# Ternary weights made by two engines, with the steps of the first attention tiles spread out

## The edit

The first comparison of each unit is taken out of VectorE's `ternary` and done by GpSimd in `below`, with a third buffer for ternary units; the thresholds are worked out a unit earlier in `thresholds`. Folds alternate between two pairs of banks (`fold_bank`), and ScalarE evicts a unit two steps after it, and does its relu last in a step. The attention steps get other numbers on all engines (distances that were one or two steps are now mostly two or three), tile 0's are laid differently between the units, and for later tiles `place` gives one step per unit without gaps. `ffn1` of tile 0 lags seven units instead of four, seven more units are loaded before the output weights, the matmuls of `wce_s` and `wo_s` are cut into four parts, and `GT` is made over four banks.

```diff
-LAG = 4
-LEAD0 = 26
+LAG = 7
+LEAD0 = 22
-    return (u - (NU - 8)) % 3
+    return (0, 1, 2, 11, 12)[(u - (NU - 8)) % 5]
+    tern_s = at(204800, "tern_s", [P, 2, D], BF16)
+    tern_r = at(R + 26624, "tern_r", [P, D], BF16)
+    pG = bank[1:5]
+    def tern(u):
+        return tern_r[:] if u % 3 == 2 else tern_s[:, u % 3]
+    def fold_bank(u, half):
+        return pO[half] if u % 2 == 0 else pY[half]
     def first_pos(u):
-        return u if u < 13 else u - 3 if 16 <= u < NPJ else -1
+        return u + 4 if u < 12 else u - 1 if u >= 17 else -1
     def place(i, unit_no):
-        if i == 0:
-            return unit_no - LEAD0
-        return unit_no // 3 * 2 + unit_no % 3 if unit_no % 3 < 2 else -1
+        return unit_no - LEAD0 if i == 0 else unit_no
 # SyncE: order of the first loads
+        for u in range(4):
+            load_unit(u)
         for dst, src in [(A_s[:], avec), ...
-        for u in range(4, 8):
+        for u in range(4, 11):
             load_unit(u)
         sy.dma_start(out=wo_s[:], ...
-            if u == NPJ + 9:
+            if u == NPJ + 12:
                 load_xn2T(0)
 # GpSimd
+        def below(u):
+            if u < NPJ:
+                g.wait_ge(v_sc, u // 4 + 1)
+            else:
+                g.wait_ge(v_sc, DCH + u - NPJ + 1)
+            if u >= 3:
+                g.wait_ge(p_wt, u - 2 if u < NPJ + 3 else NPJ + 2 * (u - NPJ - 2))
+            g.tensor_scalar(out=tern(u), in0=unit(u), scalar1=-1.0, scalar2=half_mean(u),
+                            op0=ALU.mult, op1=ALU.is_gt).then_inc(g_neg, 1)
+        for u in range(NU):
+            below(u)
...
 # ScalarE, attention steps: rstd1(b) 6, evict1 5, 7, 12, 14 (were 5, 6, 11, 12),
 # scan_in 10, 16 (were 9, 15), decay 12, 18 (were 10, 16), norm2 26, 27, 32, 33 (were 21, 22, 27, 28)
         for u in range(NU):
-            if u >= NPJ + LAG:
-                relu(0, u - NPJ - LAG)
-            if u:
-                evict_w(u - 1)
+            if u >= 2:
+                evict_w(u - 2)
+            attention(first_pos(u), 0)
             if u < 30:
-                abs_sum(u + 4)
+                abs_sum(u + 5)
...
+            c = u - NPJ - LAG
+            attention(place(0, c), 1)
+            if c >= 1:
+                relu(0, c - 1)
 # VectorE
-            if pos == 2:
+            if pos == 3:
                 norm1(a)
...
-            if 14 <= pos < 18:
-                residual(4 * a + pos - 14)
+            if 18 <= pos < 22:
+                residual(4 * a + pos - 18)
...
-            if 20 <= pos < 24:
-                residual(4 * b + pos - 20)
+            if 24 <= pos < 28:
+                residual(4 * b + pos - 24)
...
         def ternary(u):
...
-            ve.tensor_scalar(out=t, in0=unit(u), scalar1=-1.0, scalar2=h, op0=ALU.mult,
-                             op1=ALU.is_gt).then_inc(v_neg, 1)
+            ve.wait_ge(g_neg, u + 1)
+            ve.scalar_tensor_tensor(out=tern(u), in0=unit(u), scalar=half_mean(u), in1=tern(u),
+                                    op0=ALU.is_gt, op1=ALU.subtract).then_inc(v_tn, 1)
 # TensorE
-            if pos == 5:
+            if pos == 6:
                 transpose1(2 * a + 1)
...
-            if 13 <= pos < 17:
-                attention_out(4 * a + pos - 13)
+            if 16 <= pos < 20:
+                attention_out(4 * a + pos - 16)
...
-            if 19 <= pos < 23:
-                attention_out(4 * b + pos - 19)
+            if 22 <= pos < 26:
+                attention_out(4 * b + pos - 22)
...
-        for u in range(NU):
-            if u >= NPJ + LAG:
-                ffn1(0, u - NPJ - LAG)
-            attention(first_pos(u), 0)
-            attention(place(0, u - NPJ - LAG), 1)
-            weights(u)
+        for u in range(NU + 1):
+            if u:
+                weights(u - 1)
+            c = u - NPJ - LAG
+            if 0 <= c < HCH - LAG:
+                ffn1(0, c)
+            attention(first_pos(u), 0)
+            attention(place(0, c) if u < NU else -1, 1)
+            if 12 <= u < 16:
+                half, part = divmod(u - 12, 2)
...
```

More of the change, by code:

```diff
@@ L124, in build_nc @@
     hfj = at(R + 32544, "hfj", [P, DCH], F32)
-    hf = at(R + 32576, "hf", [P, 2], F32)
-    sfc = at(R + 32608, "sfc", [P, 2], F32)
+    hf = at(R + 32576, "hf", [P, 4], F32)
+    sfc = at(R + 32608, "sfc", [P, 4], F32)
     GT = at(184320, "GT", [P, H], BF16)
@@ L176, in unit, with half_mean @@
         k = SLOT[u]
+        if k >= 11:
+            return xa[:, k - 9]
         return xf[:, k] if k < 3 else wu_w1[:, k - 3] if k < 7 else wu_r2[:, k - 7]
+    def half_mean(u):
+        if u < NPJ:
+            return hfj[:, u // 4:u // 4 + 1]
+        return hf[:, (u - NPJ) % 4:(u - NPJ) % 4 + 1]
+    def tern(u):
+        return tern_r[:] if u % 3 == 2 else tern_s[:, u % 3]
     sem = nc.alloc_semaphore
@@ L188, in build_nc @@
     d_x2s = [sem(f"d_x2s{i}") for i in range(2)]
-    d_u = [sem(f"d_u{i}") for i in range(11)]
+    d_u = [sem(f"d_u{i}") for i in range(13)]
     d_t = sem("d_t")
@@ L192, in build_nc @@
     d_y = [sem(f"d_y{i}") for i in range(NXF)]
-    g_ms, g_id, g_v, g_gt = sem("g_ms"), sem("g_id"), sem("g_v"), sem("g_gt")
+    g_ms, g_id, g_v, g_gt, g_neg = (sem("g_ms"), sem("g_id"), sem("g_v"), sem("g_gt"),
+                                    sem("g_neg"))
     p_gt, p_woc, p_t1, p_b, p_y, p_wt = (sem("p_gt"), sem("p_woc"), sem("p_t1"),
@@ L218, in we_before @@
             return u - 1
-        if u == NPJ:
-            return NPJ
-        return NPJ + 2 * (u - 1 - NPJ) + half + 1
+        if u < NPJ + 2:
+            return NPJ - 1 + half
+        return NPJ + 2 * (u - 2 - NPJ) + half + 1
+    def fold_bank(u, half):
+        return pO[half] if u % 2 == 0 else pY[half]
     def first_pos(u):
-        return u if u < 13 else u - 3 if 16 <= u < NPJ else -1
+        return u + 4 if u < 12 else u - 1 if u >= 17 else -1
     def place(i, unit_no):
-        if i == 0:
-            return unit_no - LEAD0
-        return unit_no // 3 * 2 + unit_no % 3 if unit_no % 3 < 2 else -1
+        return unit_no - LEAD0 if i == 0 else unit_no
     def sync_program(sy):
@@ L239, in load_unit @@
                 sy.wait_ge(v_tn, PREV[u] + 1)
+            elif SLOT[u] >= 11:
+                sy.wait_ge(a_n2, SLOT[u] - 8)
+                sy.wait_ge(d_x1s[SLOT[u] - 9], 16)
             sy.dma_start(out=unit(u), in_=unit_src(u)).then_inc(d_u[SLOT[u]], 16)
@@ L266, in sync_program @@
         sy.dma_start(out=dd_s[:], in_=dd8).then_inc(d_dd, 16)
-        for u in range(4):
-            load_unit(u)
         for s in range(2, 4):
             sy.dma_start(out=xa[:, s], in_=x_in[s]).then_inc(d_x0[s], 16)
-        for u in range(4, 8):
+        for u in range(4, 11):
             load_unit(u)
@@ L275, in sync_program @@
         sy.dma_start(out=bo_s[32:33, :], in_=bo1).then_inc(d_bo, 16)
-        for u in range(8, NU):
+        for u in range(11, NU):
             load_unit(u)
-            if u == NPJ + 9:
+            if u == NPJ + 12:
                 load_xn2T(0)
@@ L287, in gpsimd_program, with store_x1 @@
     def gpsimd_program(g):
-        def spill(grp):
+        def store_x1(grp):
             for s in (2 * grp, 2 * grp + 1):
@@ L292, in spill, with store_xn2 @@
                 g.dma_start(out=x1_d[s], in_=xa[:, s % NXA]).then_inc(d_x1s[s % NXA], 16)
+        def store_xn2(grp):
             for s in (2 * grp, 2 * grp + 1):
@@ L295, in spill, with load_x @@
                 g.dma_start(out=xn2_d[s], in_=xn2[:, s % 2]).then_inc(d_x2s[s % 2], 16)
[L297 to L302, removed]
+        def load_x(s):
+            k = s % NXA
+            g.wait_ge(a_n2, s - NXA + 1)
+            g.wait_ge(d_x1s[k], 16 * (s // NXA))
+            if s == 6:
+                g.wait_ge(v_tn, NU)
+            g.dma_start(out=xa[:, k], in_=x_in[s]).then_inc(d_x[k], 16)
+        def below(u):
+            if u < NPJ:
+                g.wait_ge(v_sc, u // 4 + 1)
[5 more added lines that the diff above has]
+                            op0=ALU.mult, op1=ALU.is_gt).then_inc(g_neg, 1)
         def store_y(s):
@@ L316, in gpsimd_program @@
                         fill=0.0, base=0, channel_multiplier=1).then_inc(g_id, 1)
[L318 to L327, removed]
+        for u in range(NU):
+            below(u)
+            if u == 12:
+                g.wait_ge(p_t1, 4)
+                g.memset(v_b[:], 0.0).then_inc(g_v, 1)
+            if u == 13:
+                g.wait_ge(g_v, 1)
+                g.dma_start(out=v_b[0:NS, :], in_=vmat).then_inc(d_v, 16)
+            if u == 24:
+                store_x1(0)
+            if u == 27:
+                g.wait_ge(p_y, 8)
+                g.memset(GT[:], 0.0).then_inc(g_gt, 1)
+            if u == 30:
+                store_xn2(0)
+                store_x1(1)
+            if u == 36:
+                store_xn2(1)
+            if u == 42:
+                load_x(4)
+                load_x(5)
+        load_x(6)
+        load_x(7)
```

(210 more changed lines are left out.)

20 lines of the change are left out of this document (9 added, 11 removed).

## What the kernel has to compute

```python
x = x + attn(layernorm(x))      # x: (16, 2048, 1024)
x = x + ffn(layernorm(x))

# attn: a linear recurrence of 16 states along the sequence
delta = sigmoid(x @ W_t.T + b_t) * 0.99 + 0.01
Bu = x @ W_b.T + b_b
h = associative_scan(a, u: h[t] = exp(A * delta)[t] * h[t-1] + Bu[t])
y = ((h @ W_c.T + b_c) + x * D) @ W_o.T + b_o

# ffn: both weights made ternary, row by row, before use
def bitlinear(x, w):
    scale = clip(mean(abs(w), axis=1), 1e-5)
    return x @ (clip(round(w / scale), -1, 1) * scale).T
h = bitlinear(x, w_fc) + gate * (x @ v.T @ fast_b.T @ u.T)   # 1024 -> 4096
out = bitlinear(relu(h) ** 2, w_proj)                        # 4096 -> 1024
```

## Where the time went without the edit

| | |
|---|---|
| median of 3 runs | 1333.4 us |
| profiled execution, its own time | 1333.92 us |
| its span | 1332.4 us |
| busy: TensorE, VectorE, ScalarE, GpSimd | 1138.4, 535.8, 385.1, 76.3 us |
| TensorE busy in 40 to 80, 160 to 200, 240 to 280 us | 10.3, 17.5, 27.6 of 40 us |
| TensorE busy from 600 us to the end | 704.7 of 732 us |
| granted TensorE clock in 120 to 160, 160 to 200 us | 0.71, 0.50 of full speed |

### Its profile

How to read it: one execution, slowest core, us unless ns; L and a number is a source line. 1 busy time by engine, 2 the same in 40 slices (tenths; PEclk the granted TensorE clock), 3 DMA queues, 4 the chain that set the end, 5 groups by cost and what they waited for, 6 DMA issues and landing times.

```text
span 1332.4 us, 16441 instructions; the slowest of 8 cores (1324.8 to 1332.4 us)
## 1 busy us (share of the span) xinstructions
PE 1138.4 (85%) x5868; PEld 546.8 (41%) x5868; DVE 535.8 (40%) x926; ACT 385.1 (29%) x657; POOL 76.3 (6%) x138
## 2 busy tenths in 40 slices
PE   0265546667998999999999999999999999999997
PEld 0232224333444444444444444444444444444443
DVE  3476765666434341434243424332333243322221
ACT  3444636664113320332023202320232024201300
POOL 1000100000010001000100010001000100000000
PEclk9998759999999999999999999999999999999999
DMA  9843573231153016101710161017101720141001
GB/s 260 266 118 111 158 193 108 79 112 64 64 164 89 17 64 191 47 17 64 189 48 17 64 174 64 16 64 171 67 17 63 155 82 17 48 126 63 1 32 48
DMA packets 66801, 123.66 MB, mean 93 GB/s; under 512 B 38017, under 2 KB 39041, under 8 KB 66706
## 3 DMA queue, kind: packets, MB, share of 16 engines
q1 hardware_dynamic: 49778, 65.55, 18.6%
q0 software_dynamic: 16944, 57.06, 12.1%
HBM read 72.69 MB, written 41.94 MB: 86 GB/s over the span
## 4 chain that ended last, share of the span: by engine, by line
PE 81%; issue 5%; DVE 4%; ACT 4%; DMA 3%; SPq 3%; ACTq 0%; DVEq 0%; POOL 0%; POOLq 0%
PE bank L834 33%; PE bank L849 32%; PE bank L776 8%; DMA xn2T<-xn_d 2%; DVE tern L642 1%; PE bank L819 1%; PE bank L867 1%; ACT w L452 1%; PE bank L753 1%; PE bank L807 1%; ACT xnT L370 1%; PE bank L762 1%; DVE tern L636 1%; PE bank L778 1%; SPq L275 1%
## 5 line engine op out<-in xcount | busy, mean ns | idle before, releaser
L834 PE MATMUL bank<-xn2T,w 128*128 128x512 bf16 x2048 | 463.0, 381 | 7.2 <-DMA xn2T<-xn_d 7.2
L849 PE MATMUL bank<-w,r 128*128 128x512 fp8e4 x2048 | 446.1, 379 | 0.0
L464 ACT ACTIVATE r<-bank 128x512 bf16<-128x512 f32 x256 | 152.8, 597 | 636.6 <-PE bank L834 636.6
L849 PEld LDWEIGHTS bank<-w,r 128*128 128x128 bf16 x2048 | 200.3, 98 | 240.5
L834 PEld LDWEIGHTS bank<-xn2T,w 128*128 128x128 bf16 x2048 | 199.0, 98 | 237.0 <-issue 13.2
L648 DVE TENSOR_TENSOR r<-r 128x1024 bf16<-128x1024 bf16 x128 | 88.5, 692 | 331.1 <-ACT r L464 331.1
L654 DVE TENSOR_TENSOR bank<-bank,srow 128x512 f32<-128x512 f32 x64 | 44.7, 699 | 285.0 <-PE bank L849 285.0
L776 PE MATMUL bank<-wod,xnT 128*128 128x512 bf16 x512 | 124.4, 387 | 9.1 <-DVE carry L546 7.1
L807 PE MATMUL bank<-ident,tern 128*128 128x128 bf16 x256 | 28.3, 281 | 86.5 <-DVE tern L642 85.1
L776 PEld LDWEIGHTS bank<-wod,xnT 128*128 128x128 bf16 x512 | 50.0, 99 | 71.2 <-issue 15.4
L819 PE MATMUL bank<-dg,tern 128*128 128x128 bf16 x256 | 36.9, 232 | 45.3 <-ACT w L452 38.3
(11 more groups left out here) (83 smaller groups left out, 662.4 us busy)
## 6 DMA issues: line engine op xcount, KB each, us to landing
x_d<-xa POOLq DMA_DIRECT2D x32, 512.0 KB, 2.9
xf<-x_d SPq DMA_DIRECT2D x32, 512.0 KB, 3.5
y_out<-xf POOLq DMA_DIRECT2D x32, 512.0 KB, 3.0
xa<-x_in POOLq DMA_DIRECT2D x28, 512.0 KB, 7.7
xf<-wfc SPq DMA_DIRECT2D x20, 512.0 KB, 3.5
xn_d<-xn POOLq DMA_DIRECT2D x32, 256.0 KB, 2.4
wu_w<-wproj SPq DMA_DIRECT2D x12, 512.0 KB, 12.8
wu_w<-wfc SPq DMA_DIRECT2D x12, 512.0 KB, 4.3
```

The lines of the kernel that those rows point to most:

```text
L464: sc.activation(out=r2[:, hc], in_=pF[(HCH * i + hc) % 3][:], func=AF.Relu).then_inc(a_relu, 1)
L834: last = te.matmul(pF[n % 3][:], w1[:, hc, dc], xn2T[:, dc], start=(dc == 0), stop=(dc == DCH - 1))
L849: last = te.matmul(pO[n % 2][:], r2[:, hc, P * (s % 4):P * (s % 4) + P], w2[:, 4 * half:4 * half + 4, hc], start=(hc == 0), stop=(hc == HC ...
```

## Forecast, written ahead of the run

No single full engine was taken as the bound: during weight-making VectorE, ScalarE and TensorE wait for each other inside each unit. 1333 - 17 (hidden part) - 35 (projection part) + 8 (later tiles) = 1289 us, range 1262 to 1318.

## Measured

Change in run time: +5.4%.

The changed kernel took 1404.8 us (median of 4 runs), 1.0542 times the time of before, with a 95% interval of 1.0521 to 1.0562: slower by some 72 us, where 1289 us had been forecast. The profiled span went from 1332.4 to 1404.4 us.

A forecast was written before the change was run, and what follows sets the result against it.

The forecast's parts named there:

- The price of the GpSimd pass: While weights are made: GpSimd's first pass costs about 1 us for 1024 elements, estimated from a 4096-element memset of 3.53 us.
- The hand-over: Hidden part: no term for GpSimd waiting on VectorE; a unit costs what ScalarE or TensorE needs, 3.4 to 3.5 us.
- The prediction's way to a slower time: Weights: GpSimd pass takes or blocks VectorE 5 us or more; second layer near 370 us, end near 1385; slower 0.05.
- The rest of the work on the weights: Until the second layer: 25 hidden units give back about 17 us, the projection part 35 us.
- the hidden unit: Units of `w_fc`: each falls from 4.15 us to 3.4 to 3.5 us, set by ScalarE or TensorE.
- the part ahead: Projection part: first layer starts at 160 instead of 195 us, 35 less, with 36 passes of 0.75 us leaving VectorE.
- The later tiles: Six tiles: old waits (17.5 and 7.1 us) go, residuals beside matmuls needing their bank cost about 33; net 8 us slower.

## Looking back

### Why the prediction was wrong

The prediction was 1289 us and the kernel took 1404.8 us. The main cause of the loss is the first ternary pass (each unit's first comparison) on GpSimd: it takes 3.7 to 4.0 us for a unit that VectorE passes in 0.75 us, and with VectorE's second comparison (the second pass) and the next unit's thresholds behind it, it forms a ring of 5.46 us for each hidden unit (a unit of `w_fc`), where a unit took 4.15 us before the change. With this pass alone put back on VectorE and everything else as changed, the kernel took 1305.2 us, and the second layer of tile 0 started at 272.1 instead of 371.2 us. Two steps of the prediction failed together: the price of this pass, and the hand-over around it, which had no term at all.

- **The price of the GpSimd pass.** This is the first step that failed. It was put at about 1 us for 1024 elements, worked out from a memset of 4096 elements in 3.53 us. A memset reads nothing and computes nothing, so it was no row for this. The pass took 3.7 us where VectorE's instructions did not lengthen it, and 2.83 us with one operation instead of two: one operation is worth 0.86 us, as much as 1024 elements of the memset (3.53 / 4 = 0.88 us), and by an estimate that prices the other one alike some 2 us of the pass are neither (2.83 less 0.86). With a pass of 1 us the same ring would have been some 2.75 us, an estimate (5.46 less 2.71), below the 3.4 to 3.5 us that the prediction gave a hidden unit. The Trainium skill's page "GPSIMD Engine Reference", section "Elementwise — side-by-side cycle accounting", gives 1.03 cycles per element for bodies of up to two operations; an estimate from it and the page's 1.2 GHz is 0.88 us. The trace does not agree: 3.70 us with two operations and 2.83 us with one.

- **The hand-over.** This is the second step that failed. The prediction priced a hidden unit by what ScalarE or TensorE needs, and so let the passes of GpSimd and VectorE overlap without a term for it. In the hidden part they don't overlap: GpSimd's threshold comes from VectorE, behind the second pass of the unit before, and GpSimd stood idle 1.74 us in most units. With the thresholds made two units ahead and nothing else altered, GpSimd worked mostly without gaps, the mean hidden unit fell from 5.57 to 3.88 us, and the kernel took 1346.2 us, 59 us less. So of the 99 us that the GpSimd pass costs the weights, some 59 are the hand-over. The other 40 remain with the pass itself: some 20 of them in the hidden part, where 3.88 us stand against 3.25 us when VectorE does both passes, and some 20 ahead of it, where the first hidden unit's second pass came at 171.3 instead of 150.9 us.

- **Overlap of the two engines.** A second pass that starts 0.1 us behind a GpSimd pass takes 2.07 us instead of 1.28, while GpSimd's stays at 3.69. The prediction's way to a slower time was a pass of 5 us or more, or one that blocks VectorE as long, with the second layer near 370 us. It measured 371.2 us: a pass of 3.7 us was enough, since the hand-over made 5.46 us of it. The Trainium skill's page "SBUF — State Buffer", section "Who interferes with whom", has a VectorE instruction with two SBUF inputs contend with a GpSimd instruction that reads SBUF. The trace agrees on the contention (2.07 against 1.28 us). That page, in "Summary: rules for kernel authors", also has the later of the two wait in full. The trace agrees in part: a second pass that began 0.1 us into a GpSimd pass of 3.69 us ended 1.5 us before it, and one that began 1.16 us into such a pass took its usual 1.28 us, but a GpSimd pass that began 0.06 us behind a second pass was 1.1 us longer (4.79 us). Late in the pass something else waits: VectorE's product for the fold's diagonal, 0.24 us long, took 0.92 us when it began 2.83 us into a GpSimd pass and ended 0.05 us behind it; begun 2.23 us into one, it kept its 0.24 us. In these rows VectorE was held up in the first 0.9 us or so of the GpSimd pass (an estimate: the delayed second pass ended 2.19 us into it and is 1.28 us long) and again near its end, and not between.

- **The rest of the work on the weights.** The prediction gave 52 us to it (17 in the hidden part, 35 ahead of it), all with the pass off VectorE. With both passes on VectorE and the rest as changed, the second layer started 55.6 us earlier than before (327.7 less 272.1). That the two figures lie so near is luck, since the 52 us were worked out for a division of work that lost 43.5 us. The gain needed no GpSimd: VectorE had room for both passes, and TensorE waited 8.1 us instead of 38.3 for the eviction of its folds. That this comes from evicting later and from four fold banks is argued, not shown: neither was run alone. Of the terms, the hidden unit was right (3.44 us on average from the start of the first layer on, against 3.4 to 3.5), and the part ahead was too hopeful: the first layer started at 176 us, not at 160.

- **The later tiles.** The prediction said that the old waits of transposes and attention output would go, and that a residual standing at the step of the matmuls that need its bank would cost about 33 us, net 8 us slower. The mechanism was right and the net was too small. TensorE waited 30.9 us for residuals and 11.4 us for transposes, 42.3 in all, where it had waited 24.6; and the stretch became 28.5 us longer, 17.7 of them by waits. The waits were put some 9 us too low, and the clock was not counted: behind one of these waits, of 2.2 us, the granted clock of two stretches of 3 us was 0.76 and 0.67 of full speed. Such a pair of stretches stands in each of six tiles, and what they lack of full speed adds up to 10.2 us, where before the change there was none; with the 17.7 us of waits that would make 27.9 of the 28.5 us, if all of it fell on work. With residuals one step earlier the waits fell to 14.7 us, the lack of clock to 1.7 us and the kernel to 1367.1 us; of the 37 us that came back, 27.6 are waits, and most of the remaining 10 go with matmuls that run at full speed again (attention output 379 instead of 401 ns on average).

Both causes add up. With the first pass on VectorE and residuals one step earlier the kernel took 1268.4 us, 0.9523 times the time before (0.9503 to 0.9543): the rest of the change is a gain, and two parts of it turned the result into a loss.

What stays open is where the 2 us of GpSimd's pass that are in neither operation go; other types, sizes or scalars were not tried. That VectorE was held up in the first 0.9 us of the pass and near its end would fit a pass that reads first and writes last, but no run shows this by itself.

### What to carry to other kernels

Price work that moves to another engine from a row of that engine which reads, computes and writes the like; where there is none, let the price be the widest term of the sum, for here a pass of 3.7 us in place of 1 us, with the hand-over behind it, turned a forecast gain into a loss. Then follow the ring: a producer is ahead only if everything it waits for is made ahead too, and a small threshold behind the long instruction of the consumer is enough to put both in a row. With the thresholds made two units ahead the kernel took 59 us less. When distances between steps are changed, check each pair that shares a buffer: here a residual that frees a bank had to stand one step further ahead of the matmuls that need it, which gave back 38 us.

### What the runs showed of the hardware

- GpSimd's tensor-with-scalar pass over 128 x 1024 fp32 values to bf16 took 3.70 us with two operations and 2.83 us with one; VectorE did the two operations in 0.75 us.
- VectorE's pass with two inputs in SBUF took 1.28 us alone and 2.07 us when it began 0.1 us behind a GpSimd pass, which kept its 3.69 us; begun 1.16 us into one, it took 1.28 us. A GpSimd pass that began 0.06 us behind such a VectorE pass took 4.79 us.
- VectorE's 128 x 128 bf16 product with a scalar, 0.24 us long, took 0.92 us when it began 2.83 us into a GpSimd pass of 3.69 us, and ended with it; begun 2.23 us into one, it took 0.24 us.
- After TensorE had stood idle for 2.2 us, and for shorter times just ahead of that, the granted clock went from its upper level (2.4 GHz) to the lower (1.2 GHz) and back: the mean of full speed was 0.76 and 0.67 in two stretches of 3 us each, and eight matmuls of 512 columns took 3.57 us there, where others took 1.73. A wait of 2.3 us that came after unbroken work from 637.5 to 657.5 us left the clock at its upper level.
